# Attention rows through DRAM, squares of s in one pass of two parts, small steps moved off VectorE, and new engine orders in a four-layer graph network

## The edit

- The four e_i rows of a graph are no longer made by TensorE and copied by ScalarE. Four small transposes of the columns of `hx` that hold e_j and e_i give them in 8 partitions; ScalarE negates them into SBUF; a DMA stores four of them to DRAM, and four DMAs read each back, broadcast over 128 partitions, into `nei`.
- The squares of s are taken in two parts (a high one and a rest) that lie in partitions 0 to 63 of one fp32r tile, so that one fp32r product sums them; VectorE forms the rest. Before, it was an fp32 product.
- The row sums of adj go from a VectorE reduction to four ScalarE copies with an accumulated output. The steps of the exponents go from VectorE to ScalarE, and of each layer norm the added epsilon and the shift go from VectorE to GpSimd, beside the power.
- The orders of all engines within a turn, the use of the PSUM banks and the waits that follow from both are laid out anew; TensorE's order is shown, those of ScalarE, GpSimd and VectorE change likewise.

```diff
+    row_dram = nc.dram_tensor("row_dram", [GRAPHS, HEADS, N], F32, kind="Internal").ap()
...
@@ -424,18 +429,36 @@
 
             def next_graph(q):
                 sp.wait_ge(a_turned, 4 * q)
-                sp.wait_ge(rowsum_ok, q)
+                sp.wait_ge(rowsum_ok, 4 * q)
                 fetch(q, q % 2)
 
             def store(q):
                 sp.wait_ge(o_ok, q + 1)
                 sp.dma_start(out_v[q], o_sb[:, :, :]).then_inc(stored, 16)
+
+            def rows_out(q):
+                sp.wait_ge(eh_ok, q + 1)
+                sp.dma_start(row_dram[q], eh[HEADS:2 * HEADS, :]).then_inc(rows_stored, 16)
+
+            def rows_in(q, i):
+                sp.wait_ge(rows_stored, 16 * (q + 1))
+                if past(q):
+                    sp.wait_ge(S_ok, 4 * (q - 1) + i + 1)
+                else:
+                    sp.wait_ge(set_dve, SET_DVE)
+                sp.dma_start(nei[:, i, :], row_dram[q, i].partition_broadcast(P)).then_inc(nei_ok[i], 16)
 
             def turn(g):
                 if there(g - 3):
                     store(g - 3)
                 if there(g + 2) and past(g + 2):
                     next_graph(g + 2)
+                if there(g - 1):
+                    rows_out(g - 1)
+                    rows_in(g - 1, 0)
+                    rows_in(g - 1, 1)
+                    rows_in(g - 1, 2)
+                    rows_in(g - 1, 3)
 
             run(turn)
             sp.wait_ge(stored, 16 * GRAPHS)
...
@@ -479,10 +504,17 @@
                 pool.tensor_tensor(bn_rs[:, :], bn_ve[:, :], half_pow[:, 0:2], ALU.pow).then_inc(set_pool, 1)
 
             def norm(i, q):
+                pool.wait_ge(ln_mv_ok[i], q + 1)
+                pool.wait_ge(ln_rs_ok[i], q)
+                pool.tensor_tensor(ln_ve[i][:, :], ln_mv[i][:, :, 1], eps_col[:, :], ALU.add).then_inc(ln_ve_ok[i], 1)
+                pool.wait_ge(ln_nm_ok[i], q)
+                pool.tensor_tensor(ln_ng[i][:, :], ln_mv[i][:, :, 0], minus_col[:, :], ALU.mult).then_inc(ln_ng_ok[i], 1)
                 pool.wait_ge(ln_ve_ok[i], q + 1)
-                pool.wait_ge(ln_nm_ok[i], q)
                 pool.wait_ge(h_ok[i], q)
                 pool.tensor_tensor(ln_rs[i][:, :], ln_ve[i][:, :], half_pow[:, 0:T], ALU.pow).then_inc(ln_rs_ok[i], 1)
+                pool.wait_ge(ln_rs_ok[i], q + 1)
+                pool.wait_ge(ln_ng_ok[i], q + 1)
+                pool.tensor_tensor(ln_nm[i][:, :], ln_ng[i][:, :], ln_rs[i][:, :], ALU.mult).then_inc(ln_nm_ok[i], 1)
 
             def dis_pow(q):
...
@@ -635,6 +666,15 @@
                                          scale=ln_rs[i][:, t:t + 1])
                 ins.then_inc(h_ok[i], 1)
 
+            def degrees(q):
+                act.wait_ge(a_loaded, 16 * (q + 1))
+                act.wait_ge(degs_ok, 2 * q)
+                for t in range(T):
+                    if past(4 * q + t):
+                        act.wait_ge(rowsum_ok, 4 * q + t)
+                    act.activation(summed[:, :], a_nat[:, t, :], ACT.Copy, accum_out=rowsum[:, t:t + 1]
+                                   ).then_inc(rowsum_ok, 1)
+
             def take_aT(q, j):
                 b = q % 2
...
@@ -683,7 +723,10 @@
             def square_s(q):
                 act.wait_ge(s_lin, q + 1)
                 act.wait_ge(lr_ok, 2 * q)
-                act.activation(s_sq[:, :], bank(S_BANK), ACT.Square, bias=bse[:, 0:1]).then_inc(s_sq_ok, 1)
+                act.wait_ge(dist, 4 * q)
+                act.activation(sq_parts[:, :], bank(S_BANK)[0:64, :], ACT.Square, bias=bse[0:64, 0:1])
+                act.activation(s_sq[32:64, :], bank(S_BANK)[32:64, :], ACT.Square, bias=bse[32:64, 0:1]
+                               ).then_inc(s_sq_ok, 1)
 
             def sides(q):
...
@@ -752,22 +795,24 @@
 
             def take_ei(q):
                 act.wait_ge(ei_lin, q + 1)
-                act.wait_ge(ei_rows, 4 * q)
+                act.wait_ge(rows_stored, 16 * q)
                 act.wait_ge(mx_ok, q)
-                act.activation(eh[:, :], bank(EI_BANK), ACT.Copy).then_inc(eh_hi_ok, 1)
-
-            def take_rows(q, i):
-                act.wait_ge(ei_rows, 4 * q + i + 1)
-                act.wait_ge(S_ok, 4 * q)
-                act.activation(nei[:, i, :], bank(ROW_BANK[i]), ACT.Copy).then_inc(nei_ok, 1)
+                act.activation(eh[:, :], bank(EI_BANK)[0:2 * HEADS, :], ACT.Identity, scale=-1.0).then_inc(eh_ok, 1)
 
             def exp_e(q):
-                act.wait_ge(ex_ok, q + 1)
+                act.wait_ge(z_ok, q + 1)
+                act.activation(steps[:, 0, :, :], z[:, :, :], ACT.Relu, scale=-0.8)
+                act.activation(steps[:, 1, :, :], z[:, :, :], ACT.Relu, scale=0.8).then_inc(steps_ok, 1)
                 act.wait_ge(gf_dve, q)
+                act.wait_ge(gf_pool, q)
+                act.activation(ee[:, 0, :, :], ex[:, :, :], ACT.Exp)
+                act.activation(ee[:, 1, :, :], ex[:, :, :], ACT.Exp, scale=0.2)
+                act.wait_ge(steps_ok, q + 1)
                 act.wait_ge(v2_ok, q)
                 act.wait_ge(ue_ok, q)
-                act.activation(ee[:, :, :, :].rearrange("p k t h -> p (k t h)"),
-                               ex[:, :, :, :].rearrange("p k t h -> p (k t h)"), ACT.Exp).then_inc(ee_ok, 1)
+                act.activation(ee[:, 2:4, :, :].rearrange("p k t h -> p (k t h)"),
+                               steps[:, :, :, :].rearrange("p k t h -> p (k t h)"), ACT.Exp, scale=-1.0
+                               ).then_inc(ee_ok, 1)
 
             flat = "p t h s c -> p (t h s c)"
...
                          ).then_inc(s_lin, 1)
 
             def do_sq(q):
 
-                pe.wait_ge(s_sq_ok, q + 1)
-                pe.matmul(bank(S_BANK), neg_sq[:, :], s_sq[:, :], start=False, stop=True, skip_group_check=True
+                pe.wait_ge(sq_parts_ok, q + 1)
+                pe.matmul(bank(S_BANK), neg_sq[:, :], sq_parts[:, :], start=False, stop=True, skip_group_check=True
                           ).then_inc(s_all, 1)
...
 
             def do_ei(q):
-                pe.wait_ge(hT_ok[3], q + 1)
-                pe.wait_ge(bf_ok, 2 * q)
-                if first(q):
-                    pe.wait_ge(set_dve, 11)
-                pe.matmul(bank(EI_BANK), w_ei[:, :], hT[3][:, :], start=True, stop=True, skip_group_check=True
-                          ).then_inc(ei_lin, 1)
+                pe.wait_ge(hx_ok, 2 * (q + 1))
+                if there(q + 1):
+                    pe.wait_ge(ker_ok, 4 * q + 6)
+                else:
+                    pe.wait_ge(q2_ok, 4 * q + 1)
+                for t in range(T):
+                    ins = pe.transpose(bank(EI_BANK)[0:2 * HEADS, t * P:(t + 1) * P], hx[:, t, D:WX], ident[:, :])
+                ins.then_inc(ei_lin, 1)
 
             def do_guard(q):
                 pe.wait_ge(mxd_ok, q + 1)
-                if there(q + 1):
-                    pe.wait_ge(ker_ok, 4 * q + 5)
-                else:
-                    pe.wait_ge(hT_ok[3], q + 1)
-                pe.matmul(bank(GUARD_BANK)[:, 0:HEADS], ones[:, :], mxd[:, :], start=True, stop=True,
+                pe.wait_ge(hx_ok, 2 * q + 1)
+                pe.matmul(bank(GUARD_BANK)[:, 0:HEADS], ones[0:2 * HEADS, :], mxd[:, :], start=True, stop=True,
                           skip_group_check=True).then_inc(guarded, 1)
-
-            def do_rows(q, i):
-                if i == 0:
-                    pe.wait_ge(eh_ok, q + 1)
-                if i == 0:
-                    pe.wait_ge(eh_ok, q + 1)
-                if i == 1:
-                    if there(q + 1):
-                        pe.wait_ge(q2_ok, 4 * (q + 2))
-                    elif past(q):
-                        pe.wait_ge(nei_ok, 4 * q - 2)
-                if i == 2:
-                    pe.wait_ge(meanh_ok, q + 1)
-                if i == 3:
-                    pe.wait_ge(nei_ok, 4 * q + 1)
-                pe.matmul(bank(ROW_BANK[i]), sel[:, i, :], eh[:, :], start=True, stop=True, skip_group_check=True
-                              ).then_inc(ei_rows, 1)
 
             def do_all(q, i):
...
@@ -1303,97 +1334,97 @@
                 ins.then_inc(head_sum, 1)
 
             def turn(g):
-                if first(g + 2):
-                    turn_weights(0)
                 if there(g - 1):
                     do_nmp(g - 1)
-                if there(g - 2):
-                    do_rows(g - 2, 0)
                 if there(g):
                     aggregate(1, g)
                 if there(g - 1):
+                    do_gru_h(g - 1, 2)
                     do_gru_h(g - 1, 0)
+                    do_gru_n(g - 1, 2)
+                    do_gru_h(g - 1, 3)
                     do_gru_n(g - 1, 0)
                     do_gru_c(g - 1, 0)
+                    do_gru_h(g - 1, 1)
+                if there(g + 1):
+                    turn_a(g + 1, 1)
+                if there(g - 1):
                     do_gru_n(g - 1, 1)
                     do_gru_c(g - 1, 1)
-                    do_gru_h(g - 1, 2)
```

(215 more changed lines are left out.)

433 lines of the change are left out of this document (204 added, 229 removed).

## The program it belongs to

```python
h = relu(layernorm(x));  x = x + L0(h)   # L0: dis * (adj + I) * dis @ (h W0' + b0), masked, relu;  dis = (row sums)**-0.5
h = relu(layernorm(x));  x = x + L1(h)   # L1: (normalised adj + alpha I) @ h, then W1, b1
h = relu(layernorm(x));  x = x + L2(h)   # L2: 1x1 and 17-tap convolutions over the nodes with batch norms,
                                         #     s = h w_se' + b_se;  A = exp(-(|s_n|^2 + |s_m|^2 - 2 s_n.s_m)) * adj,
                                         #     A @ relu(h Wmsg' + bmsg), then a GRU cell of both and h
h = relu(layernorm(x));  x = x + L3(h)   # L3: 4 heads of 32; hh = h W3; e = leaky_relu(e_i + e_j), e_i = hh.a1, e_j = hh.a2,
                                         #     -inf where adj == 0; softmax over the neighbours; attn @ hh
```

## Baseline

| | before |
|---|---|
| median of three executions | 886.21 us (885.92 to 888.04) |
| the profiled execution | 884.51 us, span 882.7 us |
| TensorE (PE) busy | 809.8 us, 92% of the span |
| weight loads (PEld) busy | 721.6 us, 82% |
| VectorE (DVE) busy | 765.8 us, 87% |
| ScalarE (ACT) busy | 476.6 us, 54% |
| GpSimd (POOL) busy | 382.3 us, 43% |
| mean granted clock of TensorE | 0.976 of full speed |

### Its profile

The page is one execution under the profiler, slowest core; times in us unless marked ns, Lnnn a source line. Parts: engine busy times, 40 slices in busy tenths (PEclk is TensorE's granted clock), DMA queues, the critical chain, the costliest instruction groups (busy, mean ns, idle before and its releaser), DMA issues. The chain is left out here.

```text
span 882.7 us, 22629 instructions
## 1 busy us (share of the span) xinstructions
PE 809.8 (92%) x8265; PEld 721.6 (82%) x8296; DVE 765.8 (87%) x1852; ACT 476.6 (54%) x1012; POOL 382.3 (43%) x333
## 2 busy tenths in 40 slices
PE   0579899999999999999999999999999999999834
PEld 0569789999898989899898989899898989988624
DVE  3747589999989899999999899998999899898966
ACT  0444556566565756566565756566565746545431
POOL 3223243635535454635535454634535454625232
PEclk9889999999999999999999999999999999999967
DMA  6110101002020201102020201102020200000000
GB/s 169 60 60 3 60 1 61 2 2 73 1 73 2 74 1 21 54 1 74 1 74 1 74 1 23 52 2 74 1 74 1 73 2 14 2 1 14 1 13 25
DMA packets 29112, 29.02 MB, mean 33 GB/s; under 512 B 2302, under 2 KB 20682, under 8 KB 28874
## 3 DMA queue, kind: packets, MB, share of 16 engines
q1 hardware_dynamic: 29002, 27.58, 10.1%
HBM read 23.38 MB, written 4.19 MB: 31 GB/s over the span
## 5 line engine op out<-in xcount | busy, mean ns | idle before, releaser
L1773 DVE SCALAR_TENSOR_TENSOR S<-nei,hx,adj_on 128x512 bf16<-128x512 f32 x256 | 185.2, 787 | 8.2 <-ACT nei L762 7.4
L1052 PEld LDWEIGHTS psum<-g,aT 128*128 128x128 f32 x1024 | 121.2, 195 | 13.8 <-issue 13.3
L1052 PE MATMUL psum<-g,aT 128*128 128x128 f32 x1024 | 121.7, 278 | 1.7 <-DVE g L1575 1.5
L1299 PEld LDWEIGHTS psum<-gp,S 128*128 128x128 bf16 x3072 | 100.7, 98 | 16.5 <-issue 11.4
L485 POOL TENSOR_TENSOR ln_rs<-ln_ve,half_pow 128x4 f32<-128x4 f32 x64 | 71.8, 1122 | 96.3 <-DVE ln_ve L1517 93.7
L1299 PE MATMUL psum<-gp,S 128*128 128x66 bf16 x3072 | 105.8, 195 | 7.6 <-DVE S L1773 5.1
L548 POOL TENSOR_TENSOR gp<-gf,gp 128x1056 bf16<-128x1056 f32 x16 | 35.3, 2206 | 135.1 <-ACT gp L783 135.1
L954 PE MATMUL psum<-c_hi,w_hi 128*128 128x258 f32 (+1 forms) x272 | 81.6, 300 | 0.0
L956 PE MATMUL psum<-c_hi,w_lo 128*128 128x258 f32 (+1 forms) x272 | 76.7, 282 | 0.0
L955 PE MATMUL psum<-c_lo,w_hi 128*128 128x258 f32 (+1 forms) x272 | 76.4, 281 | 0.0
L568 POOL TENSOR_TENSOR fm<-ue,fm 128x512 f32<-128x512 f32 x16 | 24.4, 1526 | 105.0 <-DVE ue L1816 104.9
(11 more groups left out here) (235 smaller groups left out, 2298.3 us busy)
## 6 DMA issues: line engine op xcount, KB each, us to landing
a_nat<-in_adj_dram SPq DMA_DIRECT2D x16, 1024.0 KB, 6.1
x_in<-in_x_dram SPq DMA_DIRECT2D x16, 256.0 KB, 6.2
out_dram<-fm SPq DMA_DIRECT2D x16, 256.0 KB, 2.3
ker_kadj<-in_L_gnn_conv_w_dram SPq DMA_DIRECT2D x1, 1088.0 KB
rz<-in_L_gnn_w_ih_dram SPq DMA_DIRECT2D x1, 384.0 KB
gf<-in_L_gnn_w_hh_dram SPq DMA_DIRECT2D x1, 192.0 KB
q<-in_L_gnn_W_dram SPq DMA_DIRECT2D x2, 64.0 KB, 5.5
aB<-in_L_gnn_a_dram SPq DMA_DIRECT2D x1, 128.0 KB
```

The costliest lines, as they stand in the source:

```text
L1052: ins = pe.matmul(bank(at)[:, t * P:(t + 1) * P], aT[b][:, j, t * P:(t + 1) * P], g[:, j, :], start=(j == 0), stop=(j == T - 1), skip_grou ...
L1299: ins = pe.matmul(dst, S[i % 2][:, j, tn * P:(tn + 1) * P], gp[p][:, j, i, :, :].rearrange("p s c -> p (s c)"), start=(j == 0 and p == 0), ...
L1773: ins = dve.scalar_tensor_tensor(out=S[i % 2][:, j, :], in0=nei[:, i, :], scalar=hx[:, j, D + i:D + i + 1], in1=adj_on[b][:, j, :], op0=AL ...
```

## Timing with the edit

The kernel now needs 3.6% less time.

| | before | after |
|---|---|---|
| median | 886.07 us (885.61 to 888.04) | 854.74 us (852.63 to 855.86) |
| ratio, 95% interval | | 0.9644 (0.9623 to 0.9665) |
| span of the profiled execution | 882.7 us | 854.1 us |
| PE / DVE / ACT / POOL busy, us | 809.8 / 765.8 / 476.6 / 382.3 | 785.0 / 698.0 / 509.0 / 453.6 |
| mean granted clock of TensorE | 0.976 | 0.964 |

The kernel is 31 us faster. The first view gives each engine's busy time in stretches of the kernel after; its first line answers the earlier trace rows, the last two are the end, where the pipeline drains.

What follows compares the result with a forecast made beforehand. TensorE, busy 59.45 of 60 us in the middle, was taken as the bound. Savings of 36.9 + 11.1 - 1.4 = 46.6 us gave 840 us; with some 7 us held back, 847 us, range 834 to 874 us.

Steps and rivals of the forecast that it cites:

- The condition of the forecast: Middle of the kernel: work taken from TensorE shortens the span as long as the new order keeps it fed.
- TensorE bounds the stretch, so work taken from it shortens the span.: Typical middle stretch: TensorE is busy 59.45 of 60 us, VectorE 56.68, so removing TensorE work shortens the span.
- The sum is 46.6 us: TensorE's work over the kernel: 36.9 us from row products plus 11.1 from squares less 1.4 for e_i, or 840 us.
- the rows: TensorE's 64 row products go, saving 36.9 us of busy time at 576 ns each.
- the squares: Sum of squares on TensorE: 32 records of 634 ns become 16 of 413 ns, saving 11.1 us.
- the e_i product: On TensorE, 32 records, 16.3 us, become 64 transposes of 277 ns, 17.7 us, costing 1.4 us.
- The 7 us held back: Allowance on the sum for new waits, the DRAM way in the last graph, and waiting inside row products' 576 ns.
- VectorE's relief only adds slack.: Middle of the kernel: work taken from VectorE, including 36.5 us of row sums, does not shorten the span.
- The norms on GpSimd: Four small steps replace one; at 1122 ns, one exposed at each of 64 norms, 72 us more: 911 us.
- The way through DRAM lies open in the last graph.: Last graph: nothing else fills TensorE during the rows' DRAM trip; one reason for holding back some 7 us.

Runs made afterwards that it cites:

- Two moves: VectorE's statistics of graph g+2 behind g's kernel product, GpSimd's three kernel products together before norm and fallback: kernel before 922.15 us; with cuts and relief 895.99 us.

## Review

### Why the prediction was right, and where its reasoning was not

The forecast was 847 us, within 834 to 874, faster; measured were 854.74 us against 886.07, ratio 0.9644. The condition of the forecast, a new order that keeps TensorE fed, came true; the prediction gave no reason for it from its rows, and to that extent the number was luck.

**The main cause.** The gain comes from less work on TensorE together with an order that keeps TensorE fed. That the work alone does not make it is shown; that the order alone does not is an estimate. The work without the order: nearly all of the change in the old order (cheaper squares and e_i products, rows through DRAM, row sums and norm steps off VectorE) took 876.93 us, 9 us or 1.0% less than before, and TensorE waited for GpSimd and VectorE in every turn, 1.7 us of the 2.05 us by which its middle turns were longer than those of the kernel after. The other 22 of the 31 us came with the new order and the few steps that changed with it; in it TensorE is busy 59.98 of 60 us. The order without less work: four more products a turn, issued in the kernel after, made each turn 0.80 us longer and the kernel 13.4 us slower, so there added work counts in full. By the starts in the trace of before (from one product's start to the start of TensorE's next), the products removed held TensorE 3.4 us a turn and the new ones hold it 0.8; the difference, 2.65 us, on top of the 47.30 of a turn after would give 49.95 us, no less than before. This last is an estimate; the new order with all the old work was not run.

**"TensorE bounds the stretch, so work taken from it shortens the span."** This step failed for the kernel before. It was busy 59.45 of 60 us there, but with TensorE's three cuts made alone (row products on 8 of 512 columns, the squares as one fp32r product, the e_i product on 216 columns) the kernel took 881.72 us, 4.6 us less, where 26 to 30 were expected if TensorE's work alone set the turn: the waits that TensorE's work had covered came forward, for VectorE's step on `left_f`, an operand of the kernel products, for the maximum that guards the exponents, and for GpSimd's kernel products. In the old order the engines held the turn together, through the waits between them. The prediction's condition, that the new order keep TensorE fed, was taken for a risk; it was where most of the gain lay. The Trainium skill says in Perfetto Trace Analysis, Identifying the Most-Contended Engine, that the matmul busy share is not a good measure of how close TensorE is to roofline, because pipelined instructions look smaller in the trace. No run here measures the distance to roofline; what they show is that this share did not tell what TensorE's work is worth either: 59.45 of 60 us busy, and yet a cut of an estimated 2 us a turn (0.8 by the row products, 0.6 by the squares, some 0.5 by the e_i product) brought 0.5%.

**"The sum is 46.6 us": the terms.** They were priced by the length of a record, but records overlap. From start to start a row product held TensorE 407 ns and not 576, so the rows were worth 1.63 us a turn and not 2.3; the squares gave 0.52 us and not 0.7; the e_i product, forecast 0.1 us dearer, became 0.50 us cheaper, because a transpose holds TensorE for 89 ns on average and not for 277. The errors nearly cancel, 2.65 us a turn against 2.91, of which 2.39 arrived. The larger error was the factor: the sum counted 16 graphs, but only the turns in the full pipeline gained, and 16 x 2.39 = 38.2 us stand against the 28.6 us between the traces. The 15 intervals between the first and the last kernel product gave 24.1 us together, the stretch before them 5.6, and the end lost 1.1. The 7 us held back for such things were too few by about 8.

The Trainium skill, TensorE: Matmul & The Clock Gate, gives for a single bf16 matmul at the full clock a latency of (398 + N)/2.4 ns and an isolated gap of N/2.4 + 2.5 ns (Single matmul latency; Back-to-back issue gap); at N = 512 they make an estimated 379 and 216 ns. The fp32r products of this case agree in kind: the records of the distance products last 394 to 437 ns, and each product added lengthened a turn by 200 ns.

**"VectorE's relief only adds slack."** Right for the kernel after: with its row sums put back on VectorE, 2.28 us a turn, it took 854.84 us. In the old order the relief without any cut on TensorE (row sums and norm steps off VectorE) took 891.37 us, 0.6% more than before, and TensorE waited 0.86 us a turn for GpSimd's kernel products, which stand behind the longer norms.

**"The norms on GpSimd" as the way to a slower end.** The prediction feared 1122 ns, the length of the power, for each of the three new steps; they took 383, 391 and 254 ns, and the new order moves the kernel products ahead of the norm that stood among them; in the middle TensorE shows no wait for GpSimd.

**"The way through DRAM lies open in the last graph."** The prediction held back time for it; there and in the whole span the masked weights waited 0.2 us for those loads. The last graph gained nothing for another reason. TensorE stood 11.4 us until the third part of `gp`, a factor of the attention sums, was ready on GpSimd, behind the exponents on ScalarE and the masked weights on VectorE:

```profile
820.51 0.80 PE L1265 MATMUL psum<-wx,hsB 128*128 128x128 f32 x2
832.71 1.50 PE L1330 MATMUL psum<-gp,S 128*128 128x66 bf16 x24 [11.41 <-POOL gp L580]
```

The first attention product of the last graph began 42.5 us after the last start of a kernel product before the change, and 44.4 us after it since.

**Open.** Which parts of the order matter was not found. Two moves taken over singly from it removed the waits that they were aimed at and made the kernel slower, 922.15 us without the other changes and 895.99 us with reliefs for both engines. The comparison that gives the order 22 us also holds the exponents' steps on ScalarE, the exact forms of the squares and the e_i product, and the place that the row sums' copies write to; none of these was tried alone. And neither kernel was tried both ways: work was added to TensorE only in the new order and taken from it only in the old one, so how far the next cut on TensorE would shorten the kernel after is not known.

### What to carry to other kernels

A busy share near one does not show that an engine sets the pace of a pipeline of in-order queues: give it a little more work and a little less, and see whether the time follows both ways. Here more work cost in full after the change, and less work gave next to nothing before it; the other two trials were not made. Price a matmul from start to start and not by its record, and count only the turns in which the pipeline is full. Where the engines are balanced within some per cent, as here, a cut may pay only together with a new order, and single moves copied from a good order can cost more than they bring.

### What the runs showed of the hardware that was not expected

- Transposes to eight columns follow one another on TensorE after 109 to 111 ns in all graphs but the last, and the next product starts 28 or 29 ns after the last of four (89 ns on average), while a record lasts 281 ns.
- A small tensor operation on GpSimd (128x4) took 254 to 391 ns, the power of the same size 1112 ns.
- Some small VectorE operations ended only when a GpSimd operation beside them did. `mxd`, the maximum that guards the exponents (8x4), took 1023 to 1030 ns in thirteen graphs after the change, each time beside GpSimd's product for `ker_kadj` (128x512) and ending with it; in the last two graphs, with nothing beside it on GpSimd, it took 217 ns. Before, a step of the exponents (`ex` from `z`, 128x16) took 1259 to 1271 ns in twelve graphs, beside such a product, and 160 or 161 ns in the other four. Not every GpSimd operation did this: before the change `mxd` (then 128x4) ran beside the power and took 229 to 231 ns. No run isolated the cause. The masked weights became longer too, from 787 to 818 ns on average at the same size; why is open.
- The trace of before holds only 33 of the 64 products of `br` with `ones3`, that of after all 64, so sums of busy time over all matmuls are not compared.
